# Sum passes of a graph kernel: fp32 matmuls with one-hots widened by ScalarE in place of three bf16 parts

## The edit

The splits on VectorE go. ScalarE copies the bf16 one-hots of each step into two fp32 tiles (`wide`, two slots, 128 x 1024 each, half of them in the room of `rest`), and TensorE does one fp32 matmul of 64 columns to a tile, and one of 33 edge columns in the last pass, straight from the gathered rows and the records. The load of the one-hots waits for the widening of the slot, no longer for its matmuls.

```diff
+                HALF = UG * GT // 2
+                wide_of = [[state[:, (WU + k) * RT:(WU + k + 1) * RT].rearrange("p (t n) -> p t n", n=P) for k in range(2)],
+                           tiles("wide", [P, HALF, P], F32, 2)]
...
                     def load(h, i):
                         st = i * WU + h
-                        at_least(sp, s["acc_ps"], st - WU + 1)
+                        at_least(sp, s["wide"], 2 * (st - WU + 1))
                         sp.dma_start(hot_of[h][:].rearrange("p (g j) n -> p g (j n)", g=UG),
                                      hots[:, bass.ds(UG * st, UG), :]).then_inc(hot_in[h], 16)
                         if with_edges:
+                            at_least(sp, s["acc_ps"], st - WU + 1)
...
+                @block.scalar
+                def _(act):
+                    def tick(part):
+                        if p := part(0):
+                            h, st, n, nth = p
+                            arrived(act, hot_in, h, nth)
+                            at_least(act, s["acc_ps"], n - 2)
+                            for k in range(2):
+                                act.activation(wide_of[h % 2][k][:], hot_of[h][:, HALF * k:HALF * (k + 1), :],
+                                               ACT.Copy).then_inc(s["wide"], 1)
...
-                        if with_edges and (p := part(0)):
...
-                            dve.tensor_tensor(rest_e[h % 2][:].rearrange("p (g j) f -> p g j f", g=UG),
-                                              rec[h][:, :, :, A32:A32 + E32],
...
-                            dve.tensor_tensor(last_e[h % 2][:], rest_e[h % 2][:],
...
-                            dve.tensor_tensor(rest[h % 2][:], rows_in[h], top(rows_in[h]), ALU.subtract).then_inc(s["rest"], 1)
-                            dve.wait_ge(s["rest"], n)
-                            dve.tensor_tensor(last_of[h % 2][:], rest[h % 2][:], top(rest[h % 2]),
-                                              ALU.subtract).then_inc(s["last"], 1)
...
-                            arrived(pe, hot_in, h, nth)
+                            wide, bank = wide_of[h % 2], banks[h]
+                            pe.wait_ge(s["wide"], 2 * n)
...
-                                        pe.matmul(bank[:, at:at + E32 + 1], lhsT=hot[:, t, :],
...
-                                        pe.matmul(bank[:, at:at + E32], lhsT=hot[:, t, :], rhs=second[:, t, 1:2 * E32:2],
...
-                                        pe.matmul(bank[:, at:at + E32], lhsT=hot[:, t, :], rhs=last_e[h % 2][:, t, :],
...
+                                    pe.matmul(bank[:, g * P + D:g * P + D + E32 + 1], lhsT=wide[t // HALF][:, t % HALF, :],
+                                              rhs=rec[h][:, g, j, A32:A32 + E32 + 1], start=(j == 0), stop=(j == GT - 1),
...
                             arrived(pe, rows_ready, h, nth, UG)
-                            pe.wait_ge(s["last"], n)
...
-                                    for q in range(3):
-                                        last = pe.matmul(bank[:, g * P:g * P + D], lhsT=hot[:, g * GT + j, :],
-                                                         rhs=rows[q][:, g * GT + j, :],
...
+                                last = pe.matmul(bank[:, g * P:g * P + D], lhsT=wide[t // HALF][:, t % HALF, :],
+                                                 rhs=rows_in[h][:, t, :], start=(j == 0), stop=(j == GT - 1),
```

More of the change, by code:

```diff
@@ L2262, in sum_pass @@
             steps = NG // UG
-            s = {n: sem(f"{name}_{n}") for n in ("ids", "acc_ps", "rest", "last", "rest_e", "last_e")}
+            s = {n: sem(f"{name}_{n}") for n in ("ids", "acc_ps", "wide")}
             acc_added = [sem(f"{name}_acc_added{g}") for g in range(UG)]
@@ L2277, in sum_pass @@
                 rows_in = [state[:, h * RT:(h + 1) * RT].rearrange("p (t f) -> p t f", f=D) for h in range(WU)]
-                rest = [state[:, (WU + k) * RT:(WU + k + 1) * RT].rearrange("p (t f) -> p t f", f=D) for k in range(2)]
-                last_of = tiles("last_of", [P, UG * GT, D], BF16, 2)
+                HALF = UG * GT // 2
+                wide_of = [[state[:, (WU + k) * RT:(WU + k + 1) * RT].rearrange("p (t n) -> p t n", n=P) for k in range(2)],
+                           tiles("wide", [P, HALF, P], F32, 2)]
                 ids = tiles("ids", [P, 2 * UG], I32, 2)
@@ L2282, in sum_pass @@
                     rec = tiles("rec", [P, UG, GT, RW])
-                    rest_e = tiles("rest_e", [P, UG * GT, E32], F32, 2)
-                    last_e = tiles("last_e", [P, UG * GT, E32], BF16, 2)
                 block = stack.enter_context(nc.Block())
-                def top(x_):
-                    return x_[:].bitcast(BF16)[:, :, 1:2 * D:2]
                 @block.sync
@@ L2326, in _ @@
                     by_slot(pool, steps, WU, gather)
+                @block.scalar
[8 more added lines that the diff above has]
+                                               ACT.Copy).then_inc(s["wide"], 1)
+                    rolling(act, steps, WU, 0, tick)
                 @block.vector
@@ L2330, in tick @@
                     def tick(part):
-                        if with_edges and (p := part(0)):
-                            h, st, n, nth = p
-                            arrived(dve, rec_in, h, nth)
-                            at_least(dve, s["acc_ps"], n - 2)
-                            dve.tensor_tensor(rest_e[h % 2][:].rearrange("p (g j) f -> p g j f", g=UG),
-                                              rec[h][:, :, :, A32:A32 + E32],
-                                              rec[h][:].bitcast(BF16)[:, :, :, 2 * A32 + 1:2 * (A32 + E32):2],
-                                              ALU.subtract).then_inc(s["rest_e"], 1)
-                            dve.wait_ge(s["rest_e"], n)
-                            dve.tensor_tensor(last_e[h % 2][:], rest_e[h % 2][:],
[L2341 to L2346, removed]
-                            dve.tensor_tensor(rest[h % 2][:], rows_in[h], top(rows_in[h]), ALU.subtract).then_inc(s["rest"], 1)
-                            dve.wait_ge(s["rest"], n)
-                            dve.tensor_tensor(last_of[h % 2][:], rest[h % 2][:], top(rest[h % 2]),
-                                              ALU.subtract).then_inc(s["last"], 1)
                         if p := part(2):
@@ L2366, in tick @@
                             h, st, n, nth = p
-                            hot, bank = hot_of[h], banks[h]
-                            arrived(pe, hot_in, h, nth)
+                            wide, bank = wide_of[h % 2], banks[h]
+                            pe.wait_ge(s["wide"], 2 * n)
                             at_least(pe, acc_added[UG - 1], n - WU)
@@ L2371, in tick @@
                                 arrived(pe, rec_in, h, nth)
[L2372 to L2377, removed]
-                                        pe.matmul(bank[:, at:at + E32 + 1], lhsT=hot[:, t, :],
-                                                  rhs=first[:, g, j, 2 * A32 + 1:2 * (A32 + E32 + 1):2],
-                                                  start=(j == 0), stop=False, skip_group_check=True)
-                                        pe.matmul(bank[:, at:at + E32], lhsT=hot[:, t, :], rhs=second[:, t, 1:2 * E32:2],
-                                                  start=False, stop=False, skip_group_check=True)
-                                        pe.matmul(bank[:, at:at + E32], lhsT=hot[:, t, :], rhs=last_e[h % 2][:, t, :],
-                                                  start=False, stop=(j == GT - 1), skip_group_check=True)
@@ L2385, in tick @@
-                            arrived(pe, rows_ready, h, nth, UG)
-                            pe.wait_ge(s["last"], n)
-                            rows = (top(rows_in[h]), top(rest[h % 2]), last_of[h % 2][:])
-                            for g in range(UG):
-                                for j in range(GT):
-                                    for q in range(3):
-                                        last = pe.matmul(bank[:, g * P:g * P + D], lhsT=hot[:, g * GT + j, :],
-                                                         rhs=rows[q][:, g * GT + j, :],
-                                                         start=(j == 0 and q == 0), stop=(j == GT - 1 and q == 2),
-                                                         skip_group_check=True)
+                                for t in range(UG * GT):
+                                    g, j = t // GT, t % GT
+                                    pe.matmul(bank[:, g * P + D:g * P + D + E32 + 1], lhsT=wide[t // HALF][:, t % HALF, :],
+                                              rhs=rec[h][:, g, j, A32:A32 + E32 + 1], start=(j == 0), stop=(j == GT - 1),
+                                              skip_group_check=True)
@@ L2395, in tick @@
+                            arrived(pe, rows_ready, h, nth, UG)
+                            for t in range(UG * GT):
+                                g, j = t // GT, t % GT
```

(3 more changed lines are left out.)

## The program it belongs to

```python
def _L2_gnn_ref(x, edge_index):                       # -> the pass "sum"
    src, dst = (edge_index[0], edge_index[1])
    msgs = jnp.take(x, src, axis=0)
    return jax.ops.segment_sum(msgs, dst, num_segments=x.shape[0])

def _L3_gnn_ref(x, edge_index, edge_attr, u, batch, W1, b1, W2, b2):   # -> the pass "last"
    row, col = (edge_index[0], edge_index[1])
    msg = jnp.concatenate([x[row], edge_attr], axis=1)
    msg = msg @ W1 + b1
    agg = jax.ops.segment_sum(msg, col, num_segments=x.shape[0])
    out = jnp.concatenate([x, agg], axis=1)
    return out @ W2 + b2
...
    h = jnp.maximum(_layernorm(x, axis=-1), 0.0)
    x = x + _L2_gnn_ref(h, edge_index)
    h = jnp.maximum(_layernorm(x, axis=-1), 0.0)
    x = x + _L3_gnn_ref(h, edge_index, edge_attr_32, L3_gnn_u, batch0, ...)
```

## The kernel as it stood

| | |
|---|---|
| median of 3 runs | 10785.08 us (10774.08 to 10790.37) |
| the profiled execution | 10784.01 us, its span 10782.3 us |
| busy in the span | PE 7447.1, DVE 6626.8, ACT 5804.2, POOL 7522.3 us |
| gathers of the sum pass (L2320, 456) | 475.2 us busy, mean 1042 ns, 131.8 us idle before them |
| gathers of the last pass (L2320, 456) | 519.4 us busy, mean 1139 ns, 131.3 us idle before them |
| L2306 copies of ids, sum and last pass (56 each) | 14.2 and 25.7 us busy |
| ACT in either pass | 0 us busy |
| ACT elsewhere: 128x1024 to f32 (L2096) | mean 1041 ns |

### Its profile

The page is one execution under the profiler, slowest core; times in us unless marked ns, Lnnn a source line. Parts: engine busy times, 40 slices in busy tenths (PEclk is TensorE's granted clock), DMA queues, the critical chain, the costliest instruction groups (busy, mean ns, idle before and its releaser), DMA issues. The chain is left out here.

```text
span 10782.3 us, 370369 instructions
## 1 busy us (share of the span) xinstructions
PE 7447.1 (69%) x126133; PEld 6340.0 (59%) x126134; DVE 6626.8 (61%) x16043; ACT 5804.2 (54%) x15784; POOL 7522.3 (70%) x9327
## 2 busy tenths in 40 slices
PE   6666666646587777787777877776778856445666
PEld 5444444434476666676666766665766646445566
DVE  7444444456538888447775377764389983654686
ACT  2555555555439999448885288873279952001000
POOL 2777777777648888468886488871079955774786
PEclk8555555555599999899998999998999988558766
DMA  6222222279996666585554955557999959667887
GB/s 241 70 65 70 66 69 66 66 254 324 261 357 204 203 203 202 197 293 170 170 170 119 364 171 170 170 143 232 402 284 275 275 181 336 196 190 257 287 254 197
DMA packets 1309923, 2215.99 MB, mean 206 GB/s; under 512 B 301035, under 2 KB 756988, under 8 KB 1282814
## 3 DMA queue, kind: packets, MB, share of 16 engines
q1 hardware_dynamic: 979550, 1174.10, 34.5%
q0 software_dynamic: 217824, 515.78, 17.2%
q10 hardware_dynamic: 112320, 523.03, 12.1%
HBM read 1321.38 MB, written 845.82 MB: 201 GB/s over the span
## 5 line engine op out<-in xcount | busy, mean ns | idle before, releaser
L638 POOL DMA_INDIRECT by_src<-sort_rec,slots x1560 | 1540.7, 988 | 651.1 <-issue 650.8
L1311 POOL DMA_INDIRECT NEAR<-spread_f,gather_ids_l x1368 | 1322.4, 967 | 338.4 <-issue 253.7
L1386 ACT ACTIVATE z_l<-z_l,stat_l 128x64 f32<-128x64 f32 x5472 | 1438.1, 336 | 0.0
L772 PE MATMUL bank<-hots_t 104*128 104x512 bf16 (+3 forms) x1568 | 610.9, 465 | 725.4 <-ACT junk L597 725.3
L1474 PE MATMUL bank<-m_l,NEAR 128*128 128x64 bf16 x5472 | 557.8, 193 | 518.1 <-issue 393.0
L1474 PEld LDWEIGHTS bank<-m_l,NEAR 128*128 128x128 bf16 x5472 | 492.2, 97 | 562.5 <-issue 552.9
L772 PEld LDWEIGHTS bank<-hots_t 104*128 104x128 bf16 x1568 | 217.1, 138 | 1023.4 <-ACT junk L597 837.1
L1320 POOL TENSOR_TENSOR rest_l<-m_l 128x512 f32<-128x512 f32 x684 | 716.3, 1047 | 136.9 <-DVE m_l L1374 128.3
L1486 PE MATMUL bank<-wm_diag,zr_t_l 128*128 128x128 f32 x5472 | 805.7, 291 | 0.0
L1486 PEld LDWEIGHTS bank<-wm_diag,zr_t_l 128*128 128x128 f32 x5472 | 673.4, 194 | 156.5 <-issue 156.5
L1300 POOL TENSOR_TENSOR piece_l<-rest_l 128x512 bf16<-128x512 f32 x684 | 711.5, 1040 | 59.9 <-POOL rest_l L1320 12.2
(11 more groups left out here) (384 smaller groups left out, 26659.2 us busy)
## 6 DMA issues: line engine op xcount, KB each, us to landing
spread_f<-unit_rows_a ACTq DMA_DIRECT2D x342, 512.0 KB, 5.8
hot_t_l<-dst_hots_t SPq DMA_DIRECT2D x456, 256.0 KB
NEAR<-dst_hots SPq DMA_DIRECT2D x456, 256.0 KB, 3.3
unit_hot_a<-src_hots_t SPq DMA_DIRECT2D x342, 256.0 KB, 4.1
dst_hots<-NEAR SPq DMA_DIRECT2D x228, 256.0 KB, 2.4
dst_hots_t<-hot_t_l SPq DMA_DIRECT2D x228, 256.0 KB, 2.1
NEAR<-dst_hots_t SPq DMA_DIRECT2D x114, 512.0 KB, 12.2
spread_f<-sum_unit_rows ACTq DMA_DIRECT2D x114, 512.0 KB, 6.0
```

The costliest lines, as they stand in the source:

```text
L638: pool.indirect_dma_start(out=by_src, out_offset=bass.IndirectOffsetOnAxis(ap=slots[h][:, j:j + 1], axis=0), in_=rec[h][:, j, :], in_offse ...
L772: pe.matmul(to, lhsT=cols[:, t * P:width], rhs=cols[:, 0:width], start=True, stop=False, skip_group_check=True)
L1311: pool.indirect_dma_start(out=far_in[h % WA][:, g * GT:(g + 1) * GT, :].rearrange("p j f -> p (j f)"), out_offset=None, in_=spread_f, in_o ...
L1386: last = act.activation(z[h % WA][:, t, :], z[h % WA][:, t, :], ACT.Relu, scale=stat[h % WA][:, 2, t:t + 1])
```

## Forecast, written ahead of the run

GpSimd issuing gathers one after another was taken to bound both passes. Gains of 40 us in the sum pass and 66 in the last, with a few from the shorter drain, made 110 us: 10675 us, range 10630 to 10745.

## On the chip

Change in run time: +9.4%.

| | before | after |
|---|---|---|
| median of 8 runs each | 10780.82 us (10774.08 to 10793.46) | 11793.1 us (11787.03 to 11802.53) |
| after over before, 95% interval | | 1.0938 (1.0926 to 1.095) |
| span of the profiled execution | 10782.3 us | 11787.7 us |

The account below looks back on a forecast made before the run.

Parts of the forecast that it names:

- GpSimd's issue of gathers bounds both passes of the kernel before, and VectorE's splits stretch some of the gathers: Sum and last pass: gathers issued one after another take 5.5 and 6.0 us a step; without splits 5.1 us.
- 583 had been worked out: Either pass with every gather at the median: 5.1 us a step, so 583 us a pass.
- Sixteen fp32 matmuls take 2.0 us at full clock: TensorE's new work: 16 matmuls of 64 columns in 2.00 us, so 2.0 us a sum-pass step, 4.0 a last-pass step.
- 616 had been forecast: Last pass with the clock risen part of the way and DMA busier: 5.4 us a step, 616 us, a gain of 66.
- The clock rises because TensorE will be busy for longer stretches: Last pass: TensorE's clock was to rise from 0.67, but not all the way; at 0.67 its matmuls need about 6 us a step.
- ScalarE's widening of the one-hots fits: Both passes: ScalarE is idle, so two widenings of about 1.04 us a step fit on it.
- The strongest way to slower: Last pass: TensorE stays at half clock, 8 us a step, 912 us, 10975 us in all; slower by over 0.2%: chance 0.07.
- Its gain of 40 us: Sum pass: from 623 us to 583 us with every gather at the median, TensorE's work fitting beneath even at half clock.

## Review

### Why the prediction was wrong

The prediction was 10675 us, 110 less than before; measured were 11793.1, 1012 more. **The main cause is the granted clock of TensorE: all through both passes it stays at 0.50 of 2.4 GHz although PE is busy without a break, and one fp32 matmul takes 0.427 us there. With the streamed columns raised to 128 the same number of fp32 matmuls ran at 0.92 of the clock in the sum pass and 1.00 in the last, there at 0.224 us each, and the kernel took 10878.05 us: the half clock costs some 915 of the 1012 us.** The other error was that fp32 matmuls had been priced at 0.125 us, little over half of what they cost at full clock: with the clock up, some 97 us of loss remain, since the last pass still takes longer than before.

- **GpSimd's issue of gathers bounds both passes of the kernel before, and VectorE's splits stretch some of the gathers: right.** The gathers' longest fell from 1.982 and 1.994 us to 0.986 with the splits gone. With the splits left out of the kernel before and nothing in their place, as many bf16 matmuls on TensorE as before, the kernel took 10646.27 us against 10772.46, 126 us less, and the gathers of either pass ran in 580 and 585 us, where 583 had been worked out. The Trainium skill, SBUF — State Buffer, section "SBUF: two separate sides", has VectorE and GpSimd share a pair of ports under an exclusive lock, taken by a VectorE operation in a two-port mode or, against a GpSimd operation that reads SBUF, by one with two SBUF inputs; of the two-port mode it says that GpSimd, locked out, "cannot write the descriptors" of its DMAs. The splits have two SBUF inputs, and the trace agrees in that gathers stretched beside them and stopped stretching without them; that it was this lock, no run shows.
- **Sixteen fp32 matmuls take 2.0 us at full clock: this step failed, by a factor of nearly two.** It rested on a line of the output stage, "x16" in 2.00 us. That line has eight matmuls of the source, one for each of eight windows of nodes, and 16 records; 49 windows leave 98 records. So that line's price was 0.25 us a matmul and not 0.125. At full clock, with 128 columns streamed, a matmul of the passes then measured 0.224 (two records of 813.00 / 7272 = 0.112 us), at half clock 0.427. Thirty-two of them need 7.2 us a step at full clock, not 4.0, and that is already longer than the 5.1 us in which GpSimd issues a step's gathers. Even with the clock at 1.00 the gathers of the last pass took 799 us from first to last, where 616 had been forecast and 682 was the time before.
- **The clock rises because TensorE will be busy for longer stretches: this step failed, and it cost the most.** Busy went from 438 of 700 us to 1557 of 1562 in the last pass, and the clock fell from 0.67 to 0.50. That longer busy stretches would raise the clock was assumed: the rows at hand, 0.58 and 0.67 in the two passes before, were of bf16 work with gaps, and none was of fp32 matmuls back to back for a whole pass. Adding a bf16 matmul of 512 columns ahead of every fp32 matmul brought the clock to 1.00 and the time down to 11506.58 us, 287 less with more work done; ahead of every fourth it left the clock at 0.50 and took 12202.9 us. The Trainium skill, TensorE: Matmul & The Clock Gate, section "What's actually happening", has activity release the throttle. Read as the engine's busy time this trace contradicts it, 1557 busy us at 0.50, and the measurement decides. With PE's busy row full in both, the last pass had 0.50 with matmuls of 64 and 33 columns and 1.00 with as many of 128.
- **ScalarE's widening of the one-hots fits: right.** It took 1.048 us a tile twice a step, 228 us busy in a pass, and waited for TensorE itself.
- **The strongest way to slower was named, with a wrong size.** Half clock in the last pass was given as 8 us a step and 10975 us in all. The clock did stay at half, but at two records a matmul a step takes 13.7 us there, and the sum pass, said to fit at 4.0 us even so, takes 6.8, over the 5.1 of the gathers. Its gain of 40 us became a loss of 145. The expectation that a busier engine wins its clock back, which left a slower kernel a chance of 0.07, was the failed step above.

What carries the price: at half clock 33 columns and 64 took the same time, 6.79 and 6.86 us for 16 matmuls. At full clock 128 columns took 0.112 us a record, the half-clock price divided by 1.91, about what the clock alone would make of it. So in this kernel the streamed columns hardly set the time of an fp32 matmul up to 128 of them. The bf16 matmuls of before, with the same 128 x 128 one-hots stationary, came every 0.03 us at full clock (a window of the last pass before, where the clock is 1.00, then PE's timeline in it; start, us, instructions at the end):

```profile
10404.60:10406.10 1.50, 1.45 (x48) 1.48 (x48) 0.83 (x4) 0.00 (x0) 1.33 (x3) 1.00 1.03 374
10404.65 0.22 PE L2391 MATMUL bank<-NEAR,last_dst_hot 128*128 128x64 bf16 x2 [1.65 <-DVE last_last_of L2349]
10404.71 0.19 PE L2391 MATMUL bank<-last_last_of,last_dst_hot 128*128 128x64 bf16 x1
10404.74 0.22 PE L2391 MATMUL bank<-NEAR,last_dst_hot 128*128 128x64 bf16 x2
...
10406.03 0.19 PE L2391 MATMUL bank<-last_last_of,last_dst_hot 128*128 128x64 bf16 x1
```

The last of the 48 starts 1.38 us after the first, 0.029 us each. Three of them cost about 0.09 us a tile, the one fp32 matmul in their place 0.224.

The Trainium skill, TensorE: Matmul & The Clock Gate, section "Weight-path perf modes — Fast Weight Load (FWL) and DoubleRow", says that the fast load is on "when the number of weights is 128 and the input dtype is not FP32". That accords with the runs. Widening the one-hots would then have taken their fast load away. That a good part of the price is such a load is supported by the run with a bf16 matmul of 512 columns ahead of every fp32 one: at full clock the fp32 matmul of 33 columns then took 0.14 us from start to start, and its weight load began while the bf16 matmul streamed. No run separates the load from other fixed costs of an fp32 matmul.

Left open: by what measure the clock is granted. The fp32 matmuls of 64 and 33 columns alone, and with a bf16 matmul ahead of every fourth, stayed at 0.50; with one ahead of every matmul, and in the last pass with 128 columns each, the clock was 1.00. What decides between them, these runs do not show.

### What to carry to other kernels

Before replacing several bf16 matmuls by one fp32 matmul, count records and source matmuls apart, for one fp32 matmul was two records here, and take the price for the same stationary size: one of 0.224 us stood against three of 0.03. Ask of TensorE's clock what work went on where it was high, not only how busy the engine was: an unbroken row of fp32 matmuls of 64 and 33 columns ran at half clock for 1560 us. And look for a way to keep VectorE's subtractions with two SBUF inputs out of a stretch in which GpSimd issues gathers: taking them out, with nothing in their place and two of the three parts missing from the sums, was worth 1.1%, so no replacement for them in these two passes had more than that to win from shorter gathers.

### What the runs showed of the hardware

- Unread work can pay: 5472 bf16 matmuls of 512 columns put between the fp32 matmuls raised the clock from 0.50 to 1.00 and took 287 us off the kernel. A quarter as many left it at 0.50 and added 410 us.
- An fp32 matmul with a 128 x 128 stationary tile cost the same with 33 and with 64 streamed columns at half clock (6.79 and 6.86 us for 16), and 128 columns at full clock took 0.224 us. Behind a bf16 matmul of 512 columns one of 33 columns took 0.14 us.
- With VectorE's subtractions left out of the kernel before, DMA carried 284 GB/s in the last pass at a busy share of 0.90, and no gather there was longer than 0.975 us.
